# Attention scores: one pair in four takes the even head's mask from ScalarE's copies instead of TensorE's products

### What does this kernel compute?

```python
scores = jnp.einsum('bhqd,bhkd->bhqk', q / math.sqrt(HEAD_DIM), k)
scores = scores + attention_bias                      # float32, 2x16x1024x1024, read from HBM
scores = jnp.where(src_mask, -jnp.inf, scores)        # one mask per batch
probs = jax.nn.softmax(scores, axis=-1)
ctx = jnp.einsum('bhqk,bhkd->bhqd', probs, v)
```

### Which lines change?

For the fourth pair of a tile (heads 6 and 7, `m == 3`), TensorE no longer makes the two mask products. ScalarE copies the two halves of the mask from SBUF into banks 0 and 1 (`mask_last`), the first behind the second half of head 2's exponential and the second behind the first half of head 3's. TensorE waits for both copies before it starts that pair's QK, which adds to the banks as before. The other three pairs stay as they were.

```diff
@@ qk_pair (TensorE)
                         last = mm(ps[:, 2 * hb + half, :], QS[s % 2][part, m, qt * P:(qt + 1) * P],
-                                  KS[s % 2][part, m, half * BLK:(half + 1) * BLK], start=hb == 1, stop=True)
+                                  KS[s % 2][part, m, half * BLK:(half + 1) * BLK], start=hb == 1, stop=True,
+                                  skip_group_check=m == 3)
@@ body (TensorE)
                     if ahead:
-                        pe.wait_ge(ttr_done, HPC * i + j + 2)
-                        mask_even(ahead[1])
+                        if ahead[2] == 3:
+                            pe.wait_ge(mask_put, 2 * i + 2)
+                        else:
+                            pe.wait_ge(ttr_done, HPC * i + j + 2)
+                            mask_even(ahead[1])
                         pe.wait_ge(ttr_done, HPC * i + j + 3)
                         qk_pair(*ahead)
@@ ScalarE
+            def mask_last(s, qt, half):
+                if half == 0:
+                    act.wait_ge(ttr_done, HPC * (s * QT + qt) + 5)
+                go(ps[:, half, :], MN[:, qt, half * BLK:(half + 1) * BLK], ACT.Copy).then_inc(mask_put, 1)
+
             def body(s, qt):
                 i = s * QT + qt
+                if s == 0 and qt == 0:
+                    act.wait_ge(mask_done, QT)
+                if s == DC and qt < 3:
+                    act.wait_ge(mask_done, (QT + 1, 2 * QT - 2, 2 * QT)[qt])
...
                         go(PT[:, e, r, half * BLK:(half + 1) * BLK], ps[:, 4 + (16 * i + 2 * j + half) % TBANKS, :], ACT.Exp,
                            scale=-1.0).then_inc(exp_done, 1)
+                        if (j, half) in ((2, 1), (3, 0)):
+                            mask_last(s, qt, j - 2)
                         if j % 2 and j < HPC - 1:
                             from_max(i, j + 2, half)
```

More of the change, by code:

```diff
@@ L273, in build @@
         ld_x = [sem(f"ld_x{b}") for b in range(B)]
-        ld_m0, mask_done, masked = sem("ld_m0"), sem("mask_done"), sem("masked")
+        ld_m0, mask_done, masked, mask_put = sem("ld_m0"), sem("mask_done"), sem("masked"), sem("mask_put")
         ld_m1 = [sem(f"ld_m1_{t}") for t in range(QT)]
```

### What does the profiler show before the change?

How to read it: one execution, slowest core, us unless ns; L and a number is a source line. 1 busy time by engine, 2 the same in 40 slices (tenths; PEclk the granted TensorE clock), 3 DMA queues, 4 the chain that set the end, 5 groups by cost and what they waited for, 6 DMA issues and landing times.

```text
span 1176.4 us, 27194 instructions
## 1 busy us (share of the span) xinstructions
PE 1064.2 (90%) x10235; PEld 855.2 (73%) x10360; DVE 702.1 (60%) x1371; ACT 766.8 (65%) x1433; POOL 625.3 (53%) x470
## 2 busy tenths in 40 slices
PE   2988999999999999989999899998529999999995
PEld 2546777777776777767777557656529999999995
DVE  6735656665665666646663206437567787878872
ACT  3446888888887888868884233252217778787872
POOL 3836777789999777857781000000024545454533
PEclk9998999999999999989999999998658999999998
DMA  8498777799789887887770000010365777878752
GB/s 261 138 401 314 254 258 262 262 331 333 277 264 297 306 312 256 276 289 258 256 252 2 1 0 1 1 36 1 119 206 183 233 236 223 248 214 252 206 141 27
DMA packets 107238, 240.72 MB, mean 205 GB/s; under 512 B 14848, under 2 KB 55808, under 8 KB 107136
## 3 DMA queue, kind: packets, MB, share of 16 engines
q1 hardware_dynamic: 96032, 222.57, 55.3%
q0 software_dynamic: 11104, 16.71, 6.9%
HBM read 218.20 MB, written 18.94 MB: 202 GB/s over the span
## 4 chain that ended last, share of the span: by engine, by line
PE 73%; POOL 10%; DVE 6%; issue 4%; DMA 4%; ACT 2%; SPq 0%; DVEq 0%; POOLq 0%; ACTq 0%
PE ps L1007 22%; PE ps L781 16%; PE ps L724 8%; PE ps L713 6%; POOL arena_b L537 6%; PE ps L879 5%; PE ps L886 3%; PE ps L706 3%; POOL arena_b L544 3%; PE ps L687 2%; PE ps L855 1%; POOL MN L488 1%; DMA k_parts<-arena_b 1%; PE ps L838 1%; DVE tail L1465 1%
## 5 line engine op out<-in xcount | busy, mean ns | idle before, releaser
L1423 DVE CUSTOM_DVE_ANT_0 arena_b<-ps,arena_b 128x1024 f32<-128x1024 f32 x256 | 304.1, 1223 | 212.4 <-PE ps L713 192.0
L1158 ACT ACTIVATE arena_pt<-ps 128x512 f32<-128x512 f32 x512 | 282.9, 599 | 71.4 <-PE ps L781 71.2
L537 POOL TENSOR_TENSOR arena_b<-arena_b,MN 128x1024 f32<-128x1024 f32 x128 | 274.1, 2141 | 13.5 <-DMA arena_b<-in_fside 11.9
L781 PE MATMUL ps<-consts,arena_b 128*128 128x128 f32 x2048 | 269.1, 279 | 0.6 <-POOL arena_b L544 0.6
L781 PEld LDWEIGHTS ps<-consts,arena_b 128*128 128x128 f32 x2048 | 226.2, 142 | 32.3 <-issue 26.8
L544 POOL TENSOR_SCALAR arena_b<-arena_b,rowmax 128x1024 f32<-128x1024 f32 x128 | 143.5, 1121 | 109.8 <-DVE rowmax L1423 109.3
L1144 ACT ACTIVATE arena_b<-arena_b,rowmax 128x512 f32<-128x512 f32 x256 | 186.3, 728 | 16.2 <-DVE rowmax L1423 16.2
L609 POOL DMA_INDIRECT out_rows<-ysb,ctxT x46 | 90.0, 1957 | 124.2 <-DVE ysb L1712 114.2
L724 PE MATMUL ps<-arena_pt,V 128*32 128x128 f32 x4096 | 139.0, 277 | 0.7 <-DVE ctxq L1410 0.7
L724 PEld LDWEIGHTS ps<-arena_pt,V 128*32 128x32 f32 x4096 | 104.7, 110 | 46.8 <-issue 46.4
L594 POOL DMA_DIRECT2D out_rows<-arena_qk x1 | 0.8, 794 | 222.0 <-ACT arena_pt L1227 222.0
(11 more groups left out here) (235 smaller groups left out, 1755.2 us busy)
## 6 DMA issues: line engine op xcount, KB each, us to landing
arena_b<-in_fside SPq DMA_DIRECT2D x256, 512.0 KB, 4.6
arena_b<-in_e_w SPq DMA_DIRECT2D x46, 1024.0 KB, 5.7
q_parts<-arena_b SPq DMA_DIRECT2D x8, 512.0 KB, 6.9
k_parts<-arena_b SPq DMA_DIRECT2D x8, 512.0 KB, 9.0
QF<-q_parts SPq DMA_DIRECT2D x8, 512.0 KB, 6.8
QF<-k_parts SPq DMA_DIRECT2D x8, 512.0 KB, 10.6
QF<-q_parts SPq DMA_DIRECT2D x16, 256.0 KB, 5.3
QF<-k_parts SPq DMA_DIRECT2D x16, 256.0 KB, 5.1
```

The lines of the kernel that those rows point to most:

```text
L537: tt(SC[:, j, :], SC[:, j, :], m.rearrange("p a k -> p (a k)"), ALU.add).then_inc(masked, 1)
L781: last = pe.transpose(ps[:, 4 + g % TBANKS, t * P:(t + 1) * P], SC[:, j, half * BLK + t * P:half * BLK + (t + 1) * P], ident)
L1158: go(PT[:, e, r, half * BLK:(half + 1) * BLK], ps[:, 4 + (16 * i + 2 * j + half) % TBANKS, :], ACT.Exp, scale=-1.0).then_inc(exp_done, 1)
L1423: v.tensor_tensor_reduce(out=SC[:, j, :], in0=ps[:, 2 * (j % 2):2 * (j % 2) + 2, :].rearrange("p a k -> p (a k)"), in1=SC[:, j, :], scale= ...
```

### How fast was the old version?

| | before |
|---|---|
| time, median of 3 runs | 1177.95 us (1176.52 to 1182.12) |
| time of the profiled execution | 1178.27 us |
| its span | 1176.4 us |
| granted TensorE clock, mean | 0.956 |
| busy: TensorE matmul / weight load | 1064.2 us (90%) / 855.2 us (73%) |
| busy: VectorE / ScalarE / GpSimd | 702.1 us (60%) / 766.8 us (65%) / 625.3 us (53%) |
| mask products (L706), 128x512 bf16, median | 379 ns |
| DMA | 240.72 MB, mean 205 GB/s |

### Did it help?

The edit cost 2.3% of the run time.

The changed kernel takes 1205.2 us, the median of 4 runs (1203.4 to 1207.01), against 1177.69 us before in the same runs: 1.0227 times as long, 95% interval 1.0196 to 1.0257, or 27.5 us more. In the profiled executions the weights of the attention's first mask product load at 84.3 us before and 85.4 us after, and its last PV product starts at 632.7 us before and at 661.3 us after, so the attention itself takes 27.5 us longer (575.9 us against 548.4 us). The expert stage behind it begins as much later as the attention ends (first matmul at 882.2 and 910.7 us). The time is lost inside the attention.

The account below looks back on a forecast made before the run. The prediction took TensorE's fixed order to bound the attention. About 35 us of later QK starts, less 6 us absorbed, gave 1178 + 29 = 1207 us, range 1192 to 1221 us.

Parts of the forecast that it names:

- The bound and the mechanism: Attention: TensorE's fixed order bounds it; QK of the fourth pair waits for ScalarE's second copy, starting 0.9 to 1.3 us later.
- The price of the products: TensorE's order before the fourth pair's QK: two mask products worth some 0.4 us a tile, at most 14 us over 32.
- The delay of a tile: QK of the fourth pair starts 0.9 to 1.3 us later, saved products counted; about 1.1 us times 32 is 35 us.
- the absorption: TensorE's wait at QK for VectorE's row maximum, about 10 us over the attention, absorbs part of the delay: 6 us off.
- The rival of load: ScalarE: the copies' load, 1.2 us a tile, costs the time wherever they stand, making it late with everything; no chance given.
- The way in which the change would have won: ScalarE hides copies in 0.57 us idle before head 2; 32 times 0.4 us saved, giving 1165 us; chance of faster 0.07.

### Why was the prediction right, and where two of its terms were off?

The prediction was 1207 us, 29 us slower, and the kernel took 1205.2 us, 27.5 us slower.

**The bound and the mechanism held.** It said that TensorE's fixed order bounds the attention, that the two mask products are worth some 0.4 us in it, and that the copies come too late because ScalarE is behind at that place, so that QK of the fourth pair waits for the second copy. That is the main cause of the loss: in the changed kernel QK of heads 6 and 7 waits for the second copy in all 32 tiles, 39.8 us in all, and from the first transpose of head 2 to that QK it takes 3.32 us where it took 2.43. The reason lies in the pace: TensorE makes four half-head transposes in 2.07 us, while ScalarE starts on them 0.69 us later and then has three exponentials and two copies, each about 0.52 us, before QK may go. Two runs show it apart from the copies' load. With the same two copies moved two exponentials earlier in ScalarE's order the kernel took 1180.98 us, 2.6 us over the kernel before (1178.37 us beside it), so some 25 of the 27.5 us go with the place. With only the first half copied and the second half multiplied on TensorE as before, it took 1176.28 us, 2.1 us under the kernel before.

**The price of the products was about right.** With neither copies nor products for that pair (head 6 unmasked) the kernel took 1166.87 us, 11.5 us less than before; the prediction had put 14 us as the most.

**The delay of a tile was put too long.** The prediction took 0.9 to 1.3 us, 1.1 in the middle, which makes 35 us. It measured 0.90 us, which makes 29. The copy had been priced between an exponential's pace, 0.52 us, and a lone subtraction's 0.73 us. A copy's row reads 0.61 us, but the next instruction starts 0.51 to 0.54 us after the copy's start, so in this queue without gaps the pace, and not the length, was the right price.

**The step that failed is the absorption.** The prediction took 6 us off because a later TensorE would find VectorE's row maximum ready more often. That wait did not shrink: between 160 and 500 us it is 6.3 us, 7 times, before and after the change, and over the whole span it is 14.5 us before and 15.4 us after, 10 times each. (These are idle times of the weight load; the matmuls themselves sat idle for only 2.8 of the 6.3 us.) The seven waits stand at QK of heads 4 and 5, where VectorE waits for head 3's bias tile from GpSimd, in tiles that follow one in which GpSimd also prepares a part of the next batch's mask (L488). GpSimd works there without a gap from the row maximum of head 6 in the tile before, as in this one of the kernel before the change:

```profile
335.29 1.12 POOL L544 TENSOR_SCALAR arena_b<-arena_b,rowmax 128x1024 f32<-128x1024 f32 x1 [0.88 <-DVE rowmax L1423]
...
336.37 2.14 POOL L537 TENSOR_TENSOR arena_b<-arena_b,MN 128x1024 f32<-128x1024 f32 x1
...
338.46 0.59 POOL L564 DMA_DIRECT2D MN<-in_mask  x1
...
339.07 1.91 POOL L488 TENSOR_TENSOR MN<-MN,masked_at 128x1024 bf16<-128x1024 bf16 x1
...
340.95 1.12 POOL L544 TENSOR_SCALAR arena_b<-arena_b,rowmax 128x1024 f32<-128x1024 f32 x1
...
342.04 2.14 POOL L537 TENSOR_TENSOR arena_b<-arena_b,MN 128x1024 f32<-128x1024 f32 x1
...
344.32 1.22 DVE L1423 CUSTOM_DVE_ANT_0 arena_b<-ps,arena_b 128x1024 f32<-128x1024 f32 x1 [1.10 <-POOL arena_b L537]
```

Up to the end of the last GpSimd row this chain takes 8.9 us, and it takes 8.9 us after the change too. It starts from a row maximum that follows QK of heads 6 and 7, which is the very work that the copies delay, so it moves back with TensorE and gains no lead. A delay behind that QK is another matter: with the products back on TensorE and two copies made into an unused tile, TensorE lost 0.27 us a tile between the transposes of heads 4 and 5, and the same seven waits fell from 6.3 to 4.8 us. The two misses, a delay put 6 us too long and 6 us taken off for nothing, cancel, so it is luck that the predicted time came within 2 us of the measured one.

**The rival of load is small.** With those copies made into the unused tile and the products back, the kernel took 1184.37 us, 6.0 us over before. There the copies delay ScalarE's move of the finished PV, and TensorE waits 0.27 us a tile for it; in the changed kernel TensorE is late itself, and this wait doesn't grow. The way in which the change would have won, copies hidden in the 0.57 us that ScalarE idles before head 2, is closed by the row maximum of head 4: in the run with the earlier copies the first one waited for it and then held up the exponential and the transposes behind it.

The Trainium skill's page "ScalarE: Activation LUTs" (section "What ACT_TABLE_LOAD costs") gives 186 ns plus 0.833 ns an element for an activation with immediate scale and bias, and 93 ns of overlap between two in a row. For 512 elements that is an estimate of 613 ns and a pace of 520 ns; the trace agrees, with 610 ns and 0.51 to 0.54 us.

### What carries over to other kernels?

When work moves from the bounding engine to one with idle time, look at the place and not at the share: an engine that is 83% busy can still be behind just where its result is wanted, and then the bounding engine waits for a whole queue. Lay the two queues side by side from one common event, add the new instructions at their pace, and compare the end with the start of the instruction that will wait. Take credit for absorbed waits only where the awaited work doesn't itself start from the work that is being delayed.

### What did the runs show of the hardware?

ScalarE's copy of 128x512 from bf16 in SBUF into a PSUM bank took 610 ns (median of 64), and one of the same size from float32 in SBUF to SBUF 632 ns; the operand types differ too, so the two don't price the destination alone. The handover to TensorE was short: QK started 0.05 us after the second copy's end. The Trainium skill's page "PSUM — Partial Sum Buffer" (section "The four PSUM rules") says that a matmul that doesn't start a group adds to what ScalarE wrote only where the element's mark is set, as it is after a matmul wrote there, and overwrites it where the mark is clear. In this kernel matmuls of the pairs before had always written both banks; no run here tried a bank without that.
